# Expert routing in thirteen pieces instead of ten, placed one to four units later among the units of a shared feed-forward branch

### Which function is being tuned?

```python
logits = flat.astype(jnp.float32) @ router_w.T
scores = jax.nn.softmax(logits, axis=-1)
topk_w, topk_ids = lax.top_k(scores, K)
topk_w = topk_w / jnp.sum(topk_w, axis=-1, keepdims=True)
ids = topk_ids.reshape(-1)
sort_idx = jnp.argsort(ids)
tok_idx = sort_idx // K
xs = jnp.take(flat, tok_idx, axis=0)
group_sizes = jnp.bincount(ids, length=E).astype(jnp.int32)
gu = lax.ragged_dot(xs, w1, group_sizes)
...
shared = jax.nn.silu(flat @ sg) * (flat @ su) @ sd
out = residual + (routed + shared).reshape(B, S, H)
```

### What does the change do?

The routing functions are the same instructions on VectorE in the same order among themselves. `route_ids` joins the numbered pieces, the mask is cut in `route_picks` and `route_sums`, the homes in `route_homes` and `route_rest`. Piece i is run behind the product of unit i+1. On TensorE the ranks move from between gate(3) and up(3) to behind up(4), the tables from among the down products of group 0 to behind up(7), the one-hot matmuls from behind up(7) to up(10) to behind up(10) to up(13). On the queue that issues transfers, one store of `base` instead of three stands between the store of the routing weights and the wait for the expert numbers.

```diff
-            routing = {3: 1, 7: 6, 8: 7, 9: 8, 10: 9}
+            routing = {4: 1, 7: 3, 10: 6, 11: 7, 12: 8, 13: 9}
             for u in range(1, UNITS):
-                items += [gate(u)] + ([lt(3)] if u == 1 else []) + ([rt(routing[u])] if u == 3 else []) + [up(u)]
-                items += [rt(routing[u])] if u in routing and u != 3 else []
-                if u % HC == 0:
-                    items += [dn(u - HC), dn(u - HC + 1)] + ([rt(3)] if u == HC else []) + [dn(u - HC + 2), dn(u - HC + 3)]
+                items += [gate(u)] + ([lt(3)] if u == 1 else []) + [up(u)]
+                items += [rt(routing[u])] if u in routing else []
+                items += [dn(i) for i in range(u - HC, u)] if u % HC == 0 else []
             items += [xt(0), xt(1)] + [dn(i) for i in range(UNITS - HC, UNITS)]
...
                 eng.dma_start(dram.flat_w, prob[:]).then_inc(c.weights_stored, 16)
-                for i in range(3, 6):
-                    store_base(i)
+                store_base(3)
                 eng.wait_ge(F["places_known"], 1)
                 for e in range(RING):
                     load_expert(e)
-                for i in range(6, TT - 1):
+                for i in range(4, TT - 1):
                     store_base(i)
...
-                def route_mask():
+                def route_picks():
...
                     ch.add(eng.tensor_tensor(mask[:], mask[:], hit[:], ALU.add))
+                    ch.settle()
+
+                def route_sums():
                     for t in range(TT):
...
+
+                def route_rest():
+                    wide, thirds, tile = SHARED, 3 * SHARED, float(P)
                     ch.add(eng.tensor_scalar(third_at[:], odd[:], 224.0, -544.0, ALU.mult, ALU.add))
...
                 def route(i):
                     if i == 0:
-                        route_mask()
+                        route_ids()
                     elif i == 1:
+                        route_picks()
+                    elif i == 2:
+                        route_sums()
+                    elif i == 3:
                         route_counts()
-                    elif i == 2:
+                    elif i == 4:
                         route_homes()
-                    elif i == 3:
+                    elif i == 5:
+                        route_rest()
+                    elif i == 6:
                         route_places()
-                    elif i == 4:
+                    elif i == 7:
                         route_tables()
-                    elif i < 9:
-                        for t in range((i - 5) * HOT, (i - 4) * HOT):
+                    elif i < 12:
+                        for t in range((i - 8) * HOT, (i - 7) * HOT):
                             route_hot(t)
-                    elif i == 9:
+                    elif i == 12:
                         route_list()
...
                 route_scores()
-                route_ids()
                 for u in range(1, UNITS):
```

### What did one profiled run look like?

How to read it: one execution, slowest core, us unless ns; L and a number is a source line. 1 busy time by engine, 2 the same in 40 slices (tenths; PEclk the granted TensorE clock), 3 DMA queues, 4 the chain that set the end, 5 groups by cost and what they waited for, 6 DMA issues and landing times. The chain is left out here.

```text
span 1648.7 us, 14474 instructions
## 1 busy us (share of the span) xinstructions
PE 1493.2 (91%) x4304; PEld 664.6 (40%) x4305; DVE 1160.9 (70%) x1509; ACT 724.7 (44%) x1187; POOL 1057.9 (64%) x529
## 2 busy tenths in 40 slices
PE   7588999889998899997898788889999999999998
PEld 3233433334443344433343333434444444444443
DVE  4589999899999999998999994466412333323332
ACT  4566656676557666575666564311001111111111
POOL 0199898999879999899999984000003454555343
PEclk9889999899999999999999999999999999999999
DMA  4540113411114201104110014101505777787785
GB/s 128 223 165 15 35 47 106 169 40 36 34 46 176 112 29 34 40 23 188 54 34 17 19 48 170 52 23 35 193 33 152 204 210 198 205 225 228 217 244 78
DMA packets 63677, 176.58 MB, mean 107 GB/s; under 512 B 10288, under 2 KB 15152, under 8 KB 54896
## 3 DMA queue, kind: packets, MB, share of 16 engines
q1 hardware_dynamic: 47984, 138.33, 24.0%
q0 software_dynamic: 15616, 37.32, 10.5%
HBM read 142.72 MB, written 32.85 MB: 106 GB/s over the span
## 5 line engine op out<-in xcount | busy, mean ns | idle before, releaser
L1313 POOL TENSOR_TENSOR h<-h,c_rep 128x2048 f32<-128x2048 f32 x128 | 579.3, 4530 | 31.2 <-DVE h L926 26.2
L1510 PE MATMUL bank<-h,ident 128*128 128x512 f32 x916 | 449.5, 634 | 92.5 <-POOL h L1313 73.9
L697 ACT ACTIVATE bank<-delta,a_neg 128x512 f32<-128x512 f32 x512 | 335.7, 681 | 178.7 <-DVE h L926 177.9
L1510 PEld LDWEIGHTS bank<-h,ident 128*128 128x128 f32 x916 | 180.5, 202 | 336.0 <-issue 211.5
L926 DVE TENSOR_TENSOR_SCAN h<-bank,state,h 128x512 f32<-128x512 f32 x256 | 305.9, 1259 | 0.5 <-ACT bank L697 0.5
L926 DVE TENSOR_TENSOR_SCAN h<-bank,h 128x512 f32<-128x512 f32 x256 | 290.7, 1199 | 2.8 <-ACT bank L697 2.6
L916 DVE TENSOR_TENSOR h<-bank,b_rep 128x2048 f32<-128x2048 f32 (+1 forms) x105 | 227.5, 2184 | 35.9 <-ACT bank L688 24.2
L1829 PE MATMUL h_ps<-w_ring,xT 128*128 128x512 f32 x512 | 241.0, 594 | 1.8 <-PEq L393 1.8
L1737 DVE TENSOR_TENSOR xT<-xT_ps,norm_w_f 128x512 f32<-128x512 f32 x67 | 46.4, 692 | 221.5 <-PE xT_ps L1802 218.2
L1639 POOL DMA_INDIRECT out<-y,slot_token x64 | 101.0, 1579 | 124.6 <-DMA out<-y,slot_token 63.8
L1715 ACT ACTIVATE aT<-aT_ps 128x256 f32<-128x256 f32 x69 | 26.5, 384 | 255.2 <-PE aT_ps L1838 247.5
(11 more groups left out here) (235 smaller groups left out, 1587.6 us busy)
## 6 DMA issues: line engine op xcount, KB each, us to landing
w_ring<-in_w SPq DMA_DIRECT2D x32, 1024.0 KB
b_rep<-bcd SPq DMA_DIRECT2D x16, 1024.0 KB, 6.9
c_rep<-bcd SPq DMA_DIRECT2D x16, 1024.0 KB, 4.8
w_ring<-in_w SPq DMA_DIRECT2D x32, 512.0 KB
w_in<-in_w_in_x SPq DMA_DIRECT2D x32, 256.0 KB, 2.7
w_res<-in_w_in_res SPq DMA_DIRECT2D x32, 256.0 KB, 2.6
xa<-in_x SPq DMA_DIRECT2D x20, 256.0 KB, 3.0
xb<-in_x SPq DMA_DIRECT2D x16, 256.0 KB, 3.0
```

The source lines that it names most:

```text
L697: eng.activation(da[j][:], delta[:, g % 2], ACT.Exp, scale=a_neg[:, col:col + 1])\
L1313: ins = eng.tensor_tensor(h[:, q], h[:, q], c_rep[:, Q * q:Q * q + Q, :], ALU.mult)
L1510: ins = eng.matmul(y_ps[:], c.ident[:], h[:, q, j, :], start=False, stop=(q == NQ - 1 and j == Q - 1))
```

### How fast was the old version?

| | before |
|---|---|
| median of 3 runs | 1650.11 us (1650.04 to 1650.34) |
| the profiled execution, its time | 1650.53 us |
| its span | 1648.7 us |
| TensorE busy | 1493.2 us, 91% of the span |
| VectorE busy | 1160.9 us, 70% |
| ScalarE busy | 724.7 us, 44% |
| GpSimd busy | 1057.9 us, 64% |

### What happened to the run time?

New time over old: 0.9965, so close to no change.

| | before | after |
|---|---|---|
| median of 7 runs | 1650.11 us (1648.38 to 1650.56) | 1643.40 us (1642.45 to 1647.81) |
| ratio, 95% interval | | 0.9965 (0.9954 to 0.9977) |
| the profiled execution, its span | 1648.7 us | 1643.6 us |
| TensorE busy | 1493.2 us | 1487.8 us |
| VectorE busy | 1160.9 us | 1160.6 us |

What follows compares the result with a forecast made beforehand. The prediction took TensorE to bound the stage where the change acts, the shared branch. Its sum was 1650.1 - 4.4 (wait removed) + 0.4 (new wait at the one-hot matmuls) = 1646.1 us, range 1645.4 to 1647.1.

Steps and rivals of the forecast that it cites:

- The wait of 4.41 us ahead of the ranks would vanish whole: TensorE, shared branch: VectorE would end the sums 1.8 us before TensorE reaches the ranks, so the whole 4.4 us goes.
- A wait of 0.4 us would come at the first one-hot matmuls: After group 1's last down product: VectorE needs some 15.0 us, TensorE has 13.7 and 0.8 us, so it waits 0.4 us.
- The late list and the expert weights would cost nothing: List ready near 1202 us instead of 1173.5, still 13 us before the transposes; expert weights start earlier, near 1134 us.
- The slower ending that the prediction priced, a slip of 18 us: List slips 18 us against 13 us of room before the transposes, costing 5 us: 1650.7 us; slower had chance 0.03.
- What was saved would be the wait alone: TensorE, shared branch: the change only shifts work, and the 4.4 us of idle time saved ahead of the ranks reaches the end.

### Why was the prediction wrong?

The main cause of the measured outcome: TensorE, which bounds this stage, no longer stands idle for 4.41 us ahead of the rank matmuls, and because it doesn't, its clock doesn't fall, which is worth another 1.76 us. With 0.42 us of a new wait this makes 5.8 us, and the measured ratio of 0.9965 is 5.8 us as well. The forecast was 4.0 us, 1646.1 us in all, with a range of 1645.4 to 1647.1; the median was 1643.4 us.

- **The wait of 4.41 us ahead of the ranks would vanish whole.** Right. After, the mask stands ready 1.7 us (forecast 1.8) before TensorE asks for it, and the trace has no wait there.
- **A wait of 0.4 us would come at the first one-hot matmuls.** Right: 0.42 us, ended by VectorE's one-hot factors. The prediction's own terms, 15.0 us of VectorE against 13.7 + 0.8 = 14.5 us of TensorE, give 0.5 and not the 0.4 us that it states.
- **The late list and the expert weights would cost nothing.** Right. The first gather starts at 1202.56 us, 12 us before the transposes of the gathered rows (forecast 13), the first order for expert weights goes out at 1133.8 us (forecast 1134), and the last 412 us of the kernel, the experts, are as long as before. The slower ending that the prediction priced, a slip of 18 us, did not come; its 1650.7 us leaves out the 0.4 us of the sum, with which 1646.1 + 5 is 1651.1 us.
- **What was saved would be the wait alone.** This is the step that failed: the term was set at 4.4 us, and it measured 6.2 (4.41 of wait and 1.76 of slow matmuls). The price of the lower clock behind the wait was put at nothing, without a reason given. The row of the rank matmuls in the kernel before showed 1.83 us for two matmul instructions of 512 columns; the gate rows show eight in 3.60 us. The prediction used the first row for its idle time and didn't compare its length. With the clock's term the sum would have been 1650.1 - 4.41 + 0.42 - 1.76 = 1644.3 us, 0.9 us above the median.

That idleness caused the lower clock was tested and not only read off. With five extra matmuls laid into the wait of the kernel before, and nothing else moved, the rank matmuls took 1.96 us instead of 3.61 and the stretch from gate(1) up to the experts fell by 1.66 us. The times alone don't show it: the ratio says 0.7 us, with an interval from 2.1 us faster to 1.0 us slower. With the ranks of the changed kernel put one unit earlier, a wait of 5.03 us came back, the clock fell to 0.50, and the stretch grew by 8.3 us, 3.3 more than the wait; 3.2 of these are found in slower matmuls.

The profile shows the engine at one of two levels, 0.50 and 1.00. The Trainium skill's page "TensorE: Matmul & The Clock Gate", section "HAM oscillation — how this bites in real kernels", describes how a TensorE that waits for data between matmuls drops to the lower level and starts the next ones there. The trace agrees: 0.55 behind 4.41 us of idle time, 1.00 once the time was filled.

Which part of the change did it: the ranks moved behind up(3), alone, in the kernel before, left 0.98 us of wait and shortened the stretch by 5.10 us (1645.68 us in the median, beside 1650.43 us for the kernel before). The finer pieces on VectorE, with all the later places, account for the other 0.7 us: they take away the last 0.98 us of wait and bring 0.42 us elsewhere.

The median fell by 6.7 us (1650.11 to 1643.40), the ratio says 5.8 with an interval of 3.8 to 7.6, and the traced stretch from gate(1) to the experts says 5.82. The remaining 0.9 us is inside the spread. The part ahead of the change, whose instructions are the same, ended between 1061.68 and 1062.91 us in the five traces (before, after and the three variants), and the part from the experts' first matmul to the end lasted 411.9 to 412.2 us.

### What carries over to other kernels?

A wait on the engine that bounds a stage costs its own length and possibly the matmuls behind it: compare the length of the first matmuls after each wait with the same shape elsewhere, and look at the granted clock of the stretch behind the wait. The stretch of the wait itself need not show it: in the kernel before it read 1.00, and the clock fell 0.3 us into the matmuls behind it. When a producer is late, it may be enough to let the waiting engine do one more independent group first; here one moved group gave 5.1 of 5.8 us, without touching the producer. Where such work can't be found, filling the wait with matmuls that nobody reads gave 1.7 us in the trace, but its timed ratio didn't stand clear of no difference.

### What did the runs show of the hardware?

The lower clock did not follow every wait. Behind 0.98 us of idle time (ranks behind up(3)) and behind 1.82 us (the start of the experts' block, in each of the five kernels, twelve matmuls in 5.39 us) TensorE ran on at full speed. Behind 4.41 us the matmuls up to 1087.88 us lost 1.76 us; behind 5.03 us, only 0.6 us more, the loss was 3.2 us and the lower level reached into the gate group behind. In the Mamba-like layer all five traces have a wait of 4.4 to 4.5 us that ends between 296 and 298 us and one of 4.1 us that ends between 527 and 530 us, and the matmuls right behind each of these ran at 0.50.

The length of the wait alone does not decide it. Ahead of the change, in the same instructions, both kernels wait about 1.8 us for ScalarE near 1030 us. Before:

```profile
1029.99 1.09 PE L1442 MATMUL bank<-ident,flat_rows 128*128 128x128 f32 x8 [1.76 <-ACT base L780]
1031.43 3.70 PE L1423 MATMUL bank<-w_out,xs 128*128 128x512 f32 x8 [0.35 <-DVE flat_T L992]
```

After:

```profile
1029.08 1.09 PE L1451 MATMUL bank<-ident,flat_rows 128*128 128x128 f32 x8 [1.77 <-ACT base L778]
1030.52 5.21 PE L1432 MATMUL bank<-w_out,xs 128*128 128x512 f32 x8 [0.35 <-DVE flat_T L990]
```

In the trace after, the clock fell to 0.50 about 1 us after that wait had ended, and the eight matmul instructions took 5.21 us instead of 3.70. This is why gate(1) starts 0.6 us later there, although TensorE was 0.9 us ahead at the end of that wait. The kernel with the ranks one unit earlier shows the same loss (5.25 us), the two variants of the kernel before do not (3.70 us). So a wait of 1.8 us was free in one place and cost 1.5 us in another. Each kernel was traced once, and what decides between the two, and what sets the length of a slow stretch, was not tried.

The Trainium skill's same page, section "What's actually happening", says that the gate has two levels and is set by how busy the array has been recently. The trace agrees on the levels: the stretches that lay wholly within one read 0.50 or 1.00.
